# First layer of a three-block hybrid model: the sum over the batch in four column strips, with own normalisation on GpSimd

### What is the reference?

```python
# x: (8, 2048, 1024) float32; the first layer, which the change touches:
xn = layernorm(x)                          # no weights, eps 1e-5
Q = einsum('bti,id->btd', xn, Wq)
K = einsum('bti,id->btd', xn, Wk)
V = einsum('bti,id->btd', xn, Wv)
m = einsum('btd,bt->td', K, V.sum(axis=-1))      # a sum over the whole batch
s[t] = 0.96875 * s[t-1] + m[t]                   # from t = 1, s[0] = s[1]
S = s.reshape(-1, T).T
x = x + S[None] * Q
# then, none of it touched by the change:
x = x + mixture_of_depths_ffn(layernorm(x))
x = x + attn_b(layernorm(x))               # delta-rule attention and a gated MLP
x = x + mixture_of_depths_ffn(layernorm(x))
```

### Which lines change?

- The rows of a tile are rearranged on input. In the first four tiles of a block, tile j holds the 32 tokens of quarter j of four batch rows, with the own row's quarter j at partitions 32j to 32j+31; the second four tiles hold the same for the other four batch rows. Each float32 matmul of the sum then multiplies by a 128x32 matrix `wsum` and writes 32 partitions of PSUM. Four of them, one per column strip, make one half (512 columns) of a group.
- All eight tiles go through PE, so nothing is left for ACT to scale. The mean term is made by eight matmuls with one column, into `mean_sum`.
- POOL builds four `wsum` blocks by one instruction per group, and normalises the own row, in four instructions over 32 partitions x 1024 columns.
- ACT makes mean and variance of seven tiles, DVE of one. Q is evicted by one instruction of 1024 columns, between the two passes of statistics.
- PE's order per block is second group's sum, own transposes, y transposes, next block's first group, Q. The y sum has one PSUM buffer in place of two.
- The first load of x comes ahead of Wv, the later ones do not wait for a half of Wv; a unit is released by its group's sum and, in the first group, by a half of the own normalisation. DVE alone makes the row sums of Wv.

```diff
-DVE_STATS = (0, 4)
+QB = 4
+QT = P // QB
 NGRP = 2 * NT
 NUNIT = 4 * NT
 NSLOT = 8
-
-NPE = 7
...
-        yps = [es_ps.enter_context(nc.psum_tensor(f'yps{i}', [P, D], F32)) for i in range(2)]
+        yps = es_ps.enter_context(nc.psum_tensor('yps', [P, D], F32))
+        own_turn = es_ps.enter_context(nc.psum_tensor('own_turn', [P, D], BF16))
+        y_turn = es_ps.enter_context(nc.psum_tensor('y_turn', [P, D], BF16))
         qps = es_ps.enter_context(nc.psum_tensor('qps', [P, D], F32))
-        trq = es_ps.enter_context(nc.psum_tensor('trq', [P, D], BF16))
-        try_ = es_ps.enter_context(nc.psum_tensor('try', [P, D], BF16))
+        mps_sum = es_ps.enter_context(nc.psum_tensor('mean_sum', [P, 512], F32))
...
+        def tile_of(gi, j):
+            return 4 * gi + j
+
+        def wsum_of(gi, j):
+            return wsum[:, (gi % 2 * 4 + j) * QT:(gi % 2 * 4 + j + 1) * QT]
+
+        def bn_tiles(gi):
+            if gi % 2 == 0:
+                return ()
+            return (0,)
...
+            def load_unit(u):
+                k = u % NSLOT
+                s.dma_start(out=ring[:, 2 * k * D:2 * (k + 1) * D].rearrange('p (q d) -> p q d', q=2),
+                            in_=x_all[2 * u:2 * u + 2, :, :].rearrange('q p d -> p q d')).then_inc(sem(f'a_ld{k}'), 16)
+
+            load_unit(0)
             for h in range(4):
                 s.dma_start(out=wv32[:, 2 * h * D:2 * (h + 1) * D].rearrange('p (k n) -> p k n', k=2),
                             in_=wD['aWv'].rearrange('(k p) n -> p k n', p=P)[:, 2 * h:2 * h + 2, :]).then_inc(sem(f'a_wv{h}'), 16)
-            s.wait_ge(sem('a_wv1'), at('a_wv1', 16))
-            for u in range(NUNIT):
+            for u in range(1, NUNIT):
                 if u >= NSLOT:
                     old = u - NSLOT
-                    s.wait_ge(sem('a_ymm'), at('a_ymm', ymm_no(old)))
-                    if old % 4 == 3:
-                        s.wait_ge(sem('a_z'), at('a_z', old // 4 + 1))
-                    if old % 4 == 0:
-                        s.wait_ge(sem('a_ownln'), at('a_ownln', old // 4 + 1))
-                tt, bi = u // 4, 2 * (u % 4)
-                k = u % NSLOT
-                s.dma_start(out=ring[:, 2 * k * D:2 * (k + 1) * D].rearrange('p (q d) -> p q d', q=2),
-                            in_=x_all[bi:bi + 2, tt * P:(tt + 1) * P, :].rearrange('b p d -> p b d')).then_inc(sem(f'a_ld{k}'), 16)
-            s.wait_ge(sem('a_ymm'), at('a_ymm', ymm_no(4 * (NT - 2) + 1)))
-            s.wait_ge(sem('a_ownln'), at('a_ownln', NT - 1))
+                    tt, g = old // 4, old % 4 // 2
+                    s.wait_ge(sem('a_ymm'), at('a_ymm', 2 * tt + g + 1))
+                    if g == 0:
+                        s.wait_ge(sem('a_ownln'), at('a_ownln', 2 * tt + old % 2 + 1))
+                load_unit(u)
+            s.wait_ge(sem('a_ymm'), at('a_ymm', 2 * (NT - 2) + 1))
+            s.wait_ge(sem('a_ownln'), at('a_ownln', 2 * (NT - 1)))
...
+            g.memset(half4[:, :], 0.5)
+            g.drain()
             for gi in range(NGRP):
+                tt = gi // 2
                 g.wait_ge(sem('a_coef'), at('a_coef', gi + 1))
-                for j in range(4):
-                    n = 4 * gi + j
-                    if n % B >= NPE:
-                        continue
-                    if gi >= 2 and j % 2 == 0:
-                        g.wait_ge(sem('a_ymm'), at('a_ymm', ymm_no(unit_of(n - B))))
-                    g.tensor_scalar(out=diag_of(n), in0=cS['ident32'][:, :], scalar1=coef[:, n:n + 1], scalar2=1.0,
-                                    op0=ALU.mult, op1=ALU.mult).then_inc(sem('a_diag'), 1)
+                if gi >= 2:
+                    g.wait_ge(sem('a_ymm'), at('a_ymm', gi - 1))
+                w0 = gi % 2 * 4 * QT
+                g.tensor_tensor(out=wsum[:, w0:w0 + 4 * QT].rearrange('p (j t) -> p j t', j=4),
+                                in0=cS['sum32'][:, :].unsqueeze(1).to_broadcast([P, 4, QT]),
+                                in1=coef[:, 4 * gi:4 * gi + 4].unsqueeze(2).to_broadcast([P, 4, QT]), op=ALU.mult).then_inc(sem('a_diag'), 1)
+                if gi % 2 == 0:
+                    g.tensor_tensor(out=orst[:, QB * tt:QB * (tt + 1)], in0=inv8[:, 4 * gi:4 * gi + 4], in1=half4[:, :], op=ALU.pow)
+                    g.drain()
+                    if tt >= 1:
+                        g.wait_ge(sem('a_owntr'), at('a_owntr', tt))
+                    for j in range(QB):
+                        lanes, n = slice(QT * j, QT * (j + 1)), tile_of(gi, j)
+                        ii = g.tensor_scalar(out=ownln[lanes, :], in0=x_tile(n)[lanes, :], scalar1=mv[lanes, 2 * n:2 * n + 1],
+                                             scalar2=orst[lanes, QB * tt + j:QB * tt + j + 1], op0=ALU.add, op1=ALU.mult)
+                        if j % 2 == 1:
+                            ii.then_inc(sem('a_ownln'), 1)
+                        g.drain()
...
                 if gi == NGRP - 2:
-                    g.wait_ge(sem('a_ymm'), at('a_ymm', ymm_no(4 * (NT - 2) + 3)))
-                    g.wait_ge(sem('a_z'), at('a_z', NT - 1))
+                    g.wait_ge(sem('a_ymm'), at('a_ymm', 2 * (NT - 2) + 2))
...
-            def stats(gi):
-                js = [j for j in range(4) if 4 * (gi % 2) + j not in DVE_STATS]
+            def stats(gi, between=None):
+                js = [j for j in range(4) if j not in bn_tiles(gi)]
                 s.drain()
                 for q, j in enumerate(js):
-                    n = 4 * gi + j
+                    n = tile_of(gi, j)
                     u = unit_of(n)
                     s.wait_ge(sem(f'a_ld{u % NSLOT}'), at(f'a_ld{u % NSLOT}', 16 * (u // NSLOT + 1)))
-                    s.activation(out=scr_s[:, q * D:(q + 1) * D], in_=x_tile(n), func=AF.Identity, scale=1.0 / (32.0 * D),
+                    s.activation(out=scr_s[:, q * D:(q + 1) * D], in_=x_tile(n), func=AF.Identity, scale=-1.0 / D,
                                  accum_out=mv[:, 2 * n:2 * n + 1])
+                if between is not None:
+                    q_evict(between)
                 s.drain()
                 for q, j in enumerate(js):
-                    n = 4 * gi + j
-                    ii = s.activation(out=scr_s[:, q * D:(q + 1) * D], in_=x_tile(n), func=AF.Square, scale=-1.0 / 32.0,
+                    n = tile_of(gi, j)
+                    ii = s.activation(out=scr_s[:, q * D:(q + 1) * D], in_=x_tile(n), func=AF.Square,
                                       bias=mv[:, 2 * n:2 * n + 1], accum_out=mv[:, 2 * n + 1:2 * n + 2])
                 ii.then_inc(sem('a_stat'), 1)
 
-            def own_norm(tt):
-                s.wait_ge(sem('a_coef'), at('a_coef', 2 * tt + 1))
-                s.activation(out=orst[:, tt:tt + 1], in_=inv8[:, B * tt:B * tt + 1], func=AF.Sqrt)
-                s.drain()
-                s.activation(out=onmr[:, tt:tt + 1], in_=nmean[:, tt:tt + 1], func=AF.Identity, scale=orst[:, tt:tt + 1])
-                s.drain()
-                if tt >= 1:
-                    s.wait_ge(sem('a_owntr'), at('a_owntr', tt))
-                s.activation(out=ownln[:, :], in_=x_tile(B * tt), func=AF.Identity, scale=orst[:, tt:tt + 1],
-                             bias=onmr[:, tt:tt + 1]).then_inc(sem('a_ownln'), 1)
-
-            def z_scale(tt):
-                n = B * tt + NPE
-                s.wait_ge(sem('a_coef'), at('a_coef', 2 * tt + 2))
-                if tt >= 2:
-                    s.wait_ge(sem('a_ysum'), at('a_ysum', tt - 1))
-                s.activation(out=z_of(tt), in_=x_tile(n), func=AF.Identity, scale=coef[:, n:n + 1]).then_inc(sem('a_z'), 1)
-
             def q_evict(tt):
                 s.wait_ge(sem('a_qmm'), at('a_qmm', tt + 1))
-                if tt >= NT - 2:
-                    s.wait_ge(sem('a_ysum'), at('a_ysum', tt + 1))
-                for h in range(2):
-                    ii = s.activation(out=x_tok[:, tt * D + h * 512:tt * D + (h + 1) * 512],
-                                      in_=qps[:, h * 512:(h + 1) * 512], func=AF.Identity)
-                ii.then_inc(sem('a_qev'), 1)
-
-            for k, dt in enumerate((2, 3, 6, 7)):
-                if dt % 2 == 0:
-                    s.wait_ge(sem(f'a_wv{dt // 2}'), at(f'a_wv{dt // 2}', 16))
-                if k == 3:
-                    s.drain()
-                ii = s.activation(out=scr_s[:, k % 3 * D:(k % 3 + 1) * D], in_=wv32[:, dt * D:(dt + 1) * D], func=AF.Identity,
-                                  accum_out=wvs_col[:, dt:dt + 1])
-            ii.then_inc(sem('a_wvsum_s'), 1)
+                s.activation(out=x_tok[:, tt * D:(tt + 1) * D], in_=qps[:, :], func=AF.Identity, scale=32.0).then_inc(sem('a_qev'), 1)
+
             for tt in range(NT):
-                stats(2 * tt)
-                if tt >= 1:
-                    z_scale(tt - 1)
-                if tt >= 2:
-                    q_evict(tt - 2)
+                stats(2 * tt, tt - 2 if tt >= 2 else None)
                 stats(2 * tt + 1)
```

(159 more changed lines are left out.)

29 lines of the change are left out of this document (5 added, 24 removed).

### What did one profiled run look like?

One profiled execution on the slowest core, in us unless ns is written; L12 is line 12 of the kernel. 1 busy time (PEld: TensorE's weight loads), 2 busy tenths in 40 slices (PEclk: granted clock), 3 DMA queues, 4 the chain that ended last, 5 costly groups with the idle time before them and its releaser, 6 DMA issues.

```text
span 1770.6 us, 24238 instructions; the slowest of 8 cores (1765.5 to 1770.6 us)
## 1 busy us (share of the span) xinstructions
PE 1611.2 (91%) x8328; PEld 781.4 (44%) x8328; DVE 898.3 (51%) x1749; ACT 739.2 (42%) x1132; POOL 228.5 (13%) x260
## 2 busy tenths in 40 slices
PE   1899999973899998999999999999999999699997
PEld 1344444432544444445554544444444444544443
DVE  4799999698122216746442623742223666421122
ACT  4799999369322124443323312521111224614220
POOL 2222222370210014000000000000010000200002
PEclk9999999995899999999999999999999999699999
DMA  9987876585577958940100011483376000596356
GB/s 270 259 247 228 248 228 214 101 137 147 101 106 104 144 115 172 251 59 1 49 1 24 25 48 48 67 136 48 58 117 111 26 25 38 136 224 94 58 86 95
DMA packets 71654, 205.74 MB, mean 116 GB/s; under 512 B 4288, under 2 KB 6400, under 8 KB 71536
## 3 DMA queue, kind: packets, MB, share of 16 engines
q0 software_dynamic: 40432, 93.83, 33.6%
q1 hardware_dynamic: 31104, 110.38, 20.0%
HBM read 229.09 MB, written 33.82 MB: 148 GB/s over the span
## 4 chain that ended last, share of the span: by engine, by line
PE 68%; ACT 11%; DMA 7%; DVE 3%; issue 3%; ACTq 3%; POOL 2%; DVEq 1%; SPq 1%; POOLq 0%
PE v_h1ps L1279 13%; PE v_h2ps L1296 10%; PE mlp_a L2129 5%; PE mlp_a L2146 5%; ACT scr_s L501 4%; ACT scr_s L496 3%; PE mlp_a L2161 3%; PE ab_bank L1829 3%; PE ab_bank L1822 3%; PE ab_bank L1776 3%; PE ab_bank L1765 3%; PE mlp_r L2161 3%; PE ab_bank L1899 2%; PE ab_bank L1877 2%; DMA ring<-x_all 2%
## 5 line engine op out<-in xcount | busy, mean ns | idle before, releaser
L1279 PE MATMUL v_h1ps<-m_sel_fm,m_w 128*128 128x512 bf16 (+1 forms) x1152 | 228.2, 360 | 4.3 <-DMA m_w<-fW 2.4
L585 PE MATMUL yps<-ring,diag 128*128 128x512 f32 x448 | 202.9, 606 | 28.0 <-POOL diag L447 28.0
L1296 PE MATMUL v_h2ps<-m_w,m_h1q 128*128 128x512 bf16 x1024 | 222.8, 379 | 0.0
L1194 ACT ACTIVATE m_h1q<-v_h1ps,fb_s 128x512 bf16<-128x512 f32 (+1 forms) x144 | 92.0, 640 | 297.5 <-PE v_h1ps L1279 297.4
L1151 DVE SCALAR_TENSOR_TENSOR m_acc<-v_h2ps,w_sel,m_acc 128x512 f32<-128x512 f32 x96 | 71.9, 750 | 247.3 <-PE v_h2ps L1296 218.6
L1279 PEld LDWEIGHTS v_h1ps<-m_sel_fm,m_w 128*128 128x128 bf16 x1152 | 113.4, 99 | 114.6 <-issue 5.2
L671 DVE SCALAR_TENSOR_TENSOR scr_v<-ring,wvs_bc 128x1024 bf16<-128x1024 f32 x128 | 153.2, 1216 | 2.0 <-DMA ring<-x_all 1.7
L1296 PEld LDWEIGHTS v_h2ps<-m_w,m_h1q 128*128 128x128 bf16 x1024 | 99.9, 98 | 120.6
L2097 ACT ACTIVATE gate_prod<-mlp_a 128x512 bf16<-128x512 f32 x64 | 38.2, 597 | 257.0 <-PE mlp_a L2129 256.9
L585 PEld LDWEIGHTS yps<-ring,diag 128*128 128x128 f32 x448 | 84.1, 193 | 124.8 <-issue 124.8
L2146 PE MATMUL mlp_a<-xln_fm,wu_buf 128*128 128x512 bf16 x512 | 112.1, 379 | 1.9 <-DVE gate_prod L2056 1.9
(11 more groups left out here) (337 smaller groups left out, 2269.7 us busy)
## 6 DMA issues: line engine op xcount, KB each, us to landing
ring<-x_all SPq DMA_DIRECT2D x64, 1024.0 KB, 7.9
m_w<-fW POOLq DMA_DIRECT2D x15, 2048.0 KB, 17.5
sel_dram<-m_xn SPq DMA_DIRECT2D x32, 264.0 KB, 2.2
y_dram<-x_tok SPq DMA_DIRECT2D x4, 2048.0 KB, 22.3
x_tok<-y_dram SPq DMA_DIRECT2D x16, 512.0 KB, 4.4
x_tok<-y_dram POOLq DMA_DIRECT2D x16, 512.0 KB, 5.6
out<-x_tok SPq DMA_DIRECT2D x4, 2048.0 KB, 32.5
x_tok<-x_all POOLq DMA_DIRECT2D x14, 512.0 KB, 5.6
```

The source lines that it names most:

```text
L585: ii = t.matmul(yps[tt % 2][:, h * 512:(h + 1) * 512], lhsT=diag_of(n), rhs=x_tile(n)[:, h * 512:(h + 1) * 512], start=(n % B == 0), stop= ...
L1194: s.activation(out=h1q[:, ft * D + r0:ft * D + r0 + w], in_=h1ps[n % 4][:, 0:w], func=AF.Gelu_apprx_tanh, bias=fb1_s[:, q * 8 + ft:q * 8 + ...
L1279: ii = t.matmul(h1ps[n % 4][:, 0:w], lhsT=w1[:, dt * D + ft * P:dt * D + (ft + 1) * P], rhs=sel_fm[:, dt * D + r0:dt * D + r0 + w], start= ...
L1296: ii = t.matmul(h2ps[m % 4][:, :], lhsT=h1q[:, ff * D + rt * P:ff * D + (rt + 1) * P], rhs=w2[:, ff * D + h * 512:ff * D + (h + 1) * 512], ...
```

### How fast was the old version?

| what | value |
|---|---|
| time, median of 3 runs | 1771.76 us (1771.55 to 1773.07) |
| profiled execution | 1772.27 us, span 1770.6 us |
| span of the 8 cores | 1765.5 to 1770.6 us |
| busy over the span | PE 91%, DVE 51%, ACT 42%, POOL 13% |
| busy, 124 to 156 us (32 us) | PE 29.92, ACT 31.13, DVE 29.54, POOL 8.06 us |
| busy, 252 to 284 us (32 us) | PE 30.11, ACT 30.87, DVE 29.10, POOL 8.50 us |
| DMA, 252 to 284 us | share 0.76, 223 GB/s |
| DMA, 20 to 30 us | share 0.99, 327 GB/s |
| DMA, first two fortieths of the span | 270 and 259 GB/s |
| granted TensorE clock, 92 to 380 us | 1.00 |

### What happened to the run time?

Run time went up by 2.8%.

| | before | after |
|---|---|---|
| time, median | 1771.65 us (4 runs) | 1822.03 us (4 runs) |
| ratio, 95% interval | | 1.0283 (1.0262 to 1.0303) |
| span of the profiled execution | 1770.6 us | 1820.4 us |
| busy, 124 to 284 us: PE, DVE, ACT, POOL | 150.83, 146.82, 154.59, 41.11 us | 94.79, 136.52, 134.39, 98.16 us |
| granted TensorE clock, 124 to 284 us | 1.00 | 0.74 |

The account below looks back on a forecast made before the run. The prediction took ACT to bound the first layer's streaming stage, at 16.8 us per block after the change. Its terms, -12 - 6 = -18 us, gave about 1754 us; possible DVE delay made it 1756 us, range 1742 to 1776 us.

Parts of the forecast that it names:

- ACT's new limit: First layer's streaming stage: ACT left with 16.8 us per block, 0.9 to 1.0 us less than before.
- The 12 us of gain forecast for the period: Streaming stage: 0.9 to 1.0 us less per block over the 13 blocks after the DMA-bound start.
- The overlap of the four column strips: Sum's matmuls on PE: four strips expected to overlap, taking PE from near full to about half busy.
- The strongest way to a slower kernel: Sum on PE: strips run one after the other, about 19.5 us per block, 1795 us; slower overall had chance 0.17.
- POOL's four passes: Own normalisation on POOL: perhaps half of 2.59 us per pass; holding up dots, DVE's 15.5 us per block reach 17 or more.
- The start: Stage's first blocks: called DMA-bound, given no term in the sum; the gain was counted over the 13 blocks after it.
- The end of the stage: Last sums, Q and transposes before the K products: 21.6 us to about 9, but wk's load leaves 6 us of gain.

### Why was the prediction wrong?

**The main cause.** The change was forecast to be 0.9% faster and is 2.8% slower, 1822.03 us for 1771.65. The cause is the own normalisation on POOL. It is four passes of 1024 columns per block, most of them held up by DVE's dots, and they stand in a ring of dependences that takes 19.7 us per block of 128 tokens, where ACT needs 16.8 us. With one pass over 128 partitions in place of the four over 32, which leaves three quarters of the own row out, the kernel took 1772.16 us in its one run. With the four passes left, and the dots' second operand moved from SBUF to PSUM (half of the weights, used twice, and so not a usable kernel either), it took 1780.44 us and a pass fell from a median of 2621 ns to 1191 ns. Each edit alone gave back 42 to 50 of the 50 us. Both also spare DVE part of the competition (its dots took 1263 and 1214 ns in place of 1315), and both shorten the same ring, so their gains are not to be added.

**ACT's new limit: right, but not reached.** The prediction put ACT at 7 x (1.046 + 1.138) + 1.05 + 0.4 = 16.8 us per block. Once the ring was short, the period was 16.83 us with one pass and 16.90 us with the dots' weights in PSUM. ACT was then busy for 156.01 of 160 us. In the changed kernel itself it was busy for only 134.39 us. The 12 us of gain forecast for the period were there too: with one pass the 13 blocks took 218.75 us in place of the 230.3 of the kernel before, 11.6 us less. A stage that started 12.0 us later used them up, so even with the ring gone the kernel was level with the one before and not faster.

**The overlap of the four column strips: right.** The strongest way to a slower kernel was said to be that the strips run one after the other. They do not: 16 passes took 1.92 us at the full clock, 0.12 us each, where the passes of the kernel before follow each other at 7.11 / 16 = 0.44 us. That is 3.7 times faster. The Trainium skill, page "TensorE: Matmul & The Clock Gate", section "Measured speedup vs the span model", has three column strips at 2.38 times; the trace agrees that strips overlap, with 3.7 times for four. The time became slower in another way, so the rival that the prediction named did not come true.

**POOL's four passes: the step that failed.** The prediction priced a pass at half of a two-input pass, 1.3 us; alone it takes 1.19 us. It then asked what these passes would do to DVE, and not what DVE does to them: their own waits stood in its sum at nothing. While one of DVE's dots, which read two operands from SBUF, runs, a POOL pass waits: passes took 1.19, 2.2 or 3.0 to 3.1 us, and those whose rows were compared with DVE's ended about 1.0 us after the dots that ran beside them. DVE paid less: its dots rose from 1215 to 1315 ns, and its instructions of four columns from 0.17 us to as much as 1.03 us. The Trainium skill, page "SBUF — State Buffer", section "Who interferes with whom", says that a DVE instruction with two SBUF inputs contends with a GpSimd instruction that reads SBUF, and that the port pair which they share is an exclusive lock. The trace agrees, as all 40 passes between 124 and 284 us took 1187 to 1206 ns when the second input came from PSUM.

**The ring: not seen at all, the other half of the step that failed.** The prediction compared the loads of the engines, with PE, DVE and POOL all under ACT's 16.8 us, and took the fullest engine for the limit. The order of instructions makes a ring of engines that are each part idle: POOL's own passes, then POOL's coefficient matrix of the second group, then PE's sum, DVE's reading of it and the next block's first coefficients, then POOL again. In the chain of one block it measured 13.0 us on POOL, 3.7 us on PE and 2.5 us on DVE, 19.7 us with the gaps. With the coefficients put ahead of the reading of the sum on DVE, and nothing else changed, the kernel took 1795.79 us and the period fell to 18.0 us. It stopped there and not at ACT's 16.8 us because the reading of the sum still stands in DVE's order ahead of the dots, and from one reading to the next coefficients DVE's work took 18 us, 16.6 of them busy. Its dots, slowed by POOL's passes, took 1299 ns in the mean.

**The start: taken as unchanged, 19.0 us later.** The start is where the first sum of the third block begins, 97.32 us for 78.31. Part of it, worth 7.8 us, is a stall of POOL. A drain behind the load of wq holds POOL until that load has landed, at about 62 us, while the first coefficients are there at 47.4 us. Moving only the first drain gave 1820.62 us, as the next drain took over the wait; with that drain moved and all drains in the loop replaced by semaphore waits the kernel took 1814.21 us, and the third block's sum began at 89.52 us. Another part is the slow passes: with one own pass in place of four, and the drains left, that sum began 7.0 us earlier, at 90.30 us. The first dot is also 4.1 us later (37.07 for 32.96 us). That is the load of Wv and not DVE's summing of it: the last quarter of Wv lands at about 26.1 us in place of 21.8, and in both kernels its sums are done about 2.5 us later. The three figures come near the 19.0 us, but whether they add was not tested, and the order of the loads was not changed by itself.

**The end of the stage: 6 us of gain forecast, 5.2 us of loss.** The prediction let PE reach the K products about 9 us after the last block's first sum began, 12 us less than before, and gave half of that to the load of wk. Both terms were off. PE was done with all its other work only 20.8 us after that sum began (374.17 against 353.33 us): the last block's second sum waits for POOL's four own passes and begins 9.6 us after the first, and the last Q product took 5.13 us in place of 3.61. Then PE waits 5.95 us for wk. That load is issued 8.0 us after the last block's first sum (361.35 against 353.33 us), where it was 1.8 us before, and takes 18.5 us to land. That reading is from the traces alone. With one own pass PE was done after 14.5 us and waited 7.5 us for wk, so the 9 us were not reached there either.

**The lower clock: real, but not the cause.** PE had been busy for 94% of the time at a granted clock of 1.00, and is busy 59% at a mean of 0.74 in the changed kernel, between the two levels of 1.2 and 2.4 GHz. The sum of a block's second group mostly took 3.64 us, at a granted clock of 0.50, in place of the 1.92 us that the same work takes at 1.00, and this lies in the ring, 1.7 of its 19.7 us by these rows. But with one own pass the clock was 0.80 and with the dots' weights in PSUM 0.79, and the periods were 16.8 and 16.9 us. Keeping PE busy in its pauses, to hold the clock up, was not tried.

### What carries over to other kernels?

Before work is moved to an engine with time to spare, follow its program order: what stands behind the moved work, who waits for that, and whether the path comes back to the same engine. The sum round that ring, not the fullest engine, bounds the period. On POOL, count passes by columns: here four passes of 32 partitions cost four full ones. Price each with its waits for DVE instructions that read two SBUF operands; when one operand came from PSUM here, the waits went. A drain on POOL behind a load of its own queue can cost the rest of that load; a semaphore wait on the one instruction that must be done did not.

### What did the runs show of the hardware that was not expected?

- A drain on POOL waited for the queue's own load in flight. POOL stood still from 35.6 to 62.9 us, and in the run with the drain moved from 50.6 to 61.2 us; with semaphore waits in its place it went on at 51.9 us under the same load.
- The pass of 1024 columns on POOL took 1.19 us over 32 partitions and 1.19 us over 128.
- A DVE instruction reading SBUF and PSUM took 1214 ns, the same as with both operands in SBUF (1215 ns), while POOL's passes beside it lost all their waits (1187 to 1206 ns).
